# Eight buffers instead of four, and one queue for each operand, in the last matrix product of a quantized feed-forward layer

### What is the reference?

```python
def bitlinear(x, W, b):
    w_scale = jnp.clip(jnp.mean(jnp.abs(W)), EPS, None)
    Wq = _ste(W, jnp.clip(jnp.round(W / w_scale), -1.0, 1.0) * w_scale)
    x_scale = jnp.clip(jnp.max(jnp.abs(x), axis=-1, keepdims=True), EPS, None)
    xq = _ste(x, jnp.clip(jnp.round(x * (QB / x_scale)), -QB - 1.0, QB) * (x_scale / QB))
    return jnp.einsum('bnd,hd->bnh', xq, Wq) + b
...
h = bitlinear(x, W1, b1)                  # 2048 tokens x 1024 -> 4096 per core
h = jax.nn.gelu(h, approximate=False)
return bitlinear(h, W2, b2)               # 4096 -> 1024
...
x = x + gb * _L0_ffn_ref(h, ...)
```

### What does the change do?

The four buffers of each operand become eight. For the activation slices the eight are the lower half and the upper half of tensor X; for the weights, MB and W1Q, which hold nothing needed here any more, join M1 and RB. Each slice has its own semaphore out of eight. Every activation slice is now issued by SyncE and every weight slice by ScalarE. The first eight loads of a group wait for the last matmul of the group before, where the first four did.

```diff
-    H1Q2 = [XS(0, 2048), XS(2048, 4096), XS(4096, 6144), XS(6144, 8192)]
-    W2R = [M1[:, 0:1024], M1[:, 1024:2048], RB[:, 0:1024], RB[:, 1024:2048]]
+    H1Q2 = [XS(i * 2048, (i + 1) * 2048) for i in range(8)]
+    W2R = [M1[:, 0:1024], M1[:, 1024:2048], RB[:, 0:1024], RB[:, 1024:2048],
+           MB[:, 0:1024], MB[:, 1024:2048], W1Q[:, 0:1024],
+           W1Q[:, 1024:2048]]
...
             for kc in range(HC):
-                pp = kc % 4
-                srd = ["sRDa", "sRDb", "sW1a", "sW1b"][pp]
+                pp = kc % 8
+                srd = ["sRDa", "sRDb", "sW1a", "sW1b",
+                       "sW2", "sW2b", "sW2c", "sW2d"][pp]
                 wv = []
-                if kc < 4:
+                if kc < 8:
                     wv = [("sMM", last_mm)]
                     if gi == 1:
                         wv += [("sH1a", p.cnt["sH1a"]),
                                ("sH1b", p.cnt["sH1b"])]
-                elif (gi, kc - 4) in mm_vals:
-                    wv = [("sMM", mm_vals[(gi, kc - 4)])]
-                heng = "sync" if kc % 2 == 0 else "scalar"
-                weng = "scalar" if kc % 2 == 0 else "sync"
-                p.on(heng, lambda E, kc=kc, pp=pp: E.dma_start(
-                    out=H1Q2[pp], in_=h1qsp[kc]), wait=wv, inc=(srd, 16),
-                    dma=True)
-                p.on(weng, lambda E, kc=kc, pp=pp: E.dma_start(
+                elif (gi, kc - 8) in mm_vals:
+                    wv = [("sMM", mm_vals[(gi, kc - 8)])]
+                p.on("sync", lambda E, kc=kc, pp=pp: E.dma_start(
+                    out=H1Q2[pp], in_=h1qsp[kc]), wait=wv, inc=(srd, 16))
+                p.on("scalar", lambda E, kc=kc, pp=pp: E.dma_start(
                     out=W2R[pp], in_=w2qsp[kc]), wait=wv, inc=(srd, 16),
                     dma=True)
```

### Where does the old version spend its time?

One profiled execution on the slowest core, in us unless ns is written; L12 is line 12 of the kernel. 1 busy time (PEld: TensorE's weight loads), 2 busy tenths in 40 slices (PEclk: granted clock), 3 DMA queues, 4 the chain that ended last, 5 costly groups with the idle time before them and its releaser, 6 DMA issues.

```text
span 2626.6 us, 14779 instructions; the slowest of 8 cores (2604.8 to 2626.6 us)
## 1 busy us (share of the span) xinstructions
PE 930.2 (35%) x3428; PEld 337.4 (13%) x3428; DVE 1413.3 (54%) x1180; ACT 529.0 (20%) x452; POOL 191.0 (7%) x180
## 2 busy tenths in 40 slices
PE   0682342654543010047777200101111011174754
PEld 0110011221220000013333000000000000021221
DVE  1000033335534658876666765999999999601011
ACT  0213322413333221113232102121121211000000
POOL 0001000101000000023232110000000000000000
PEclk9895566777776555579989655555555565597977
DMA  6765300101000000012322661212112121196975
GB/s 203 264 224 192 144 0 24 49 33 39 24 24 32 0 0 0 0 64 99 110 104 81 221 186 48 80 40 80 56 64 80 40 80 54 66 303 204 306 238 182
DMA packets 71846, 265.45 MB, mean 101 GB/s; under 512 B 7632, under 2 KB 8016, under 8 KB 64336
## 3 DMA queue, kind: packets, MB, share of 16 engines
q1 hardware_dynamic: 36896, 142.62, 16.2%
q0 software_dynamic: 18304, 67.12, 6.9%
q10 hardware_dynamic: 16560, 54.77, 6.2%
HBM read 214.15 MB, written 50.33 MB: 101 GB/s over the span
## 4 chain that ended last, share of the span: by engine, by line
DVE 48%; DMA 18%; PE 13%; ACT 10%; issue 8%; DVEq 2%; POOL 1%; ACTq 1%; SPq 0%; POOLq 0%
DVE X L100 21%; DVE Hh L100 12%; DVE SC L100 7%; PE PB L734 6%; DMA X<-h1qsp 4%; DMA SC<-w2T 3%; PE PB L1335 3%; ACT X L100 2%; DVE M L100 2%; PE PB L306 2%; ACT SC L100 2%; DMA RB<-w2qsp 2%; DMA out_img<-SC 2%; DMA WSTG<-w2T 2%; ACT WSB L100 2%
## 5 line engine op out<-in xcount | busy, mean ns | idle before, releaser
L100 DVE TENSOR_TENSOR SC<-PB,BS 128x512 f32<-128x512 f32 x160 | 110.7, 692 | 313.0 <-PE PB L1335 238.2
L734 PE MATMUL PB<-Hh,WSB 128*128 128x512 bf16 x768 | 189.3, 413 | 190.0 <-POOLq L56 132.9
L100 DVE TENSOR_TENSOR X<-X 128x2048 bf16<-128x2048 bf16 (+1 forms) x120 | 206.8, 1723 | 15.5 <-DVE X L100 2.2
L1052 PE MATMUL PB<-Hh,W1Q 128*128 128x512 bf16 x512 | 126.3, 410 | 227.3 <-POOLq L56 193.7
L1292 PE MATMUL PB<-Hh,M 128*128 128x512 bf16 x128 | 45.9, 538 | 305.4 <-DVEq L56 305.4
L100 DVE TENSOR_SCALAR X<-X 128x2048 bf16<-128x2048 bf16 (+1 forms) x145 | 139.0, 959 | 24.2 <-DVE Hh L100 4.9
L100 ACT ACTIVATE X<-X 128x4096 bf16<-128x4096 bf16 (+1 forms) x24 | 73.2, 3048 | 372.4 <-DVEq L56 371.4
L1292 PE MATMUL PB<-X,RB 128*128 128x512 bf16 x128 | 48.1, 558 | 280.8 <-DVEq L56 280.8
L100 ACT ACTIVATE X<-SC,CPF 128x512 bf16<-128x512 f32 x128 | 92.4, 722 | 216.6 <-DVEq L56 214.4
L1335 PE MATMUL PB<-X,M 128*128 128x512 bf16 x384 | 95.4, 395 | 111.3 <-DMA M<-w2qsp 99.4
L1052 PE MATMUL PB<-Hh,RB 128*128 128x512 bf16 x512 | 121.0, 397 | 30.9 <-DVEq L56 30.8
(11 more groups left out here) (172 smaller groups left out, 1468.1 us busy)
## 6 DMA issues: line engine op xcount, KB each, us to landing
X<-h1qsp SPq DMA_DIRECT2D x48, 512.0 KB, 6.2
X<-h1qsp ACTq DMA_DIRECT2D x48, 512.0 KB, 7.4
SC<-w1T POOLq DMA_DIRECT2D x32, 512.0 KB, 5.9
WSTG<-w1T SPq DMA_DIRECT2D x32, 512.0 KB, 3.5
h1sp<-X POOLq DMA_DIRECT2D x32, 512.0 KB, 3.0
WSTG<-wmodT SPq DMA_DIRECT2D x6, 2048.0 KB, 11.3
SC<-wmodT SPq DMA_DIRECT2D x12, 1024.0 KB, 9.5
SC<-w2T SPq DMA_DIRECT2D x12, 1024.0 KB, 7.4
```

Source lines behind the costliest of these rows:

```text
L100: ins = f(*a, **k)
L734: E.matmul(PB[pp + gi][:, :], WSB[:, gi * 1024 + k * 128: gi * 1024 + (k + 1) * 128], ntile(Hh, k, j), start=(k == 0), stop=(k == KC - 1)),
L1052: E.matmul(PB[jp][:, :], w1q[hc % 4][:, k * 128:(k + 1) * 128], ntile(Hh, k, j), start=(k == 0), stop=(k == KC - 1)),
```

### What were the times without the change?

| what | value |
|---|---|
| time, median of 2 runs | 2626.85 us (2622.29 to 2631.41) |
| profiled execution, its own time | 2628.22 us |
| its span (slowest core, core 7) | 2626.6 us |
| spans of the 8 cores | 2604.8 to 2626.6 us |
| busy: PE, DVE, ACT, POOL | 930.2, 1413.3, 529.0, 191.0 us |
| start of groups 1, 2, 3 (first matmul of each) | 2303.5, 2411.2, 2518.5 us |
| loads of `h1qsp`: 48 on SyncE, 48 on ScalarE, median from issue to landing | 6.2 us, 7.4 us |

### What happened to the run time?

Change in run time: -0.85%.

The changed kernel takes 2606.25 us (median of 11 runs, 2602.34 to 2612.87) where the kernel before took 2629.01 us in the same comparison (median of 10, 2622.29 to 2637.4). The ratio is 0.9915, 95% interval 0.99 to 0.9929: 22.8 us or 0.9% faster. The forecast was 2597 us (range 2583 to 2618), 30 us faster. Executions of such a program fall into a fast and a slow state, and all medians and ratios here are of fast ones.

The account below looks back on a forecast made before the run. Transfers were taken to bound groups 1 to 3 (DMA 94% busy, 313 GB/s). Per group, 8.4 us for bytes plus some 2 for the dip less 0.5 for stores, three times 9.9, gave 30 us: 2597 us, range 2583 to 2618.

Parts of the forecast that it names:

- The groups shrink by 8.4 us for the bytes and 2 us for the dip at the start: Groups 1 to 3, last matrix product: 2.6 MB more prefetched saves 8.4 us; back-to-back weight loads filling the 255 GB/s dip, some 2.
- The extra prefetch costs the stores 0.5 us a group: Vector work between groups: extra prefetch meets the output stores, for which VectorE already waits 2.03 us at a time; 0.5 us off.
- three times 9.9 us: Predicted net gain for three groups of the last matrix product, after the store cost: 30 us in all.
- TensorE sets a floor of 62.6 us a group: Matmuls of a group: 5.9 plus 30 times 1.89 us; loads that never lag return at most 13.5 us a group, 40 in all.
- The case for slower: Eight slices in flight queue with stores: each store's wait grows 2 us over eight stores, group rate 313 to 300 GB/s; near 2640 us.

### Why was the prediction right, and which terms were off?

**Main cause: fetch moved ahead of the groups, into vector work that goes on anyway.** The last matrix product reads 768 KB for every slice, in three groups of 32 slices. From ScalarE's first weight load to the last matmul of a group the kernel before needed 79.6 us for the 23.6 MB it had not yet asked for, 297 GB/s; the changed kernel needs 71.1 us for 21.0 MB, 295 GB/s. The rate is the same and there is less to fetch, because eight activation slices (4.2 MB) and not 1.6 MB of slices are fetched while VectorE empties the banks. The windows of both kernels over that stretch and the gap before it (busy of PE, PEld, DVE, ACT, POOL, then PEclk, DMA share, GB/s), the kernel before on core 7:

```profile
2380.20:2406.90 26.70, 0.00 (x0) 0.00 (x0) 10.39 (x15) 6.50 (x8) 3.79 (x7) 0.59 0.36 125
2406.90:2487.50 80.60, 62.16 (x256) 23.53 (x256) 0.69 (x1) 0.00 (x0) 0.54 (x1) 0.94 0.92 297
```

and the kernel after on core 2:

```profile
2369.10:2400.30 31.20, 0.00 (x0) 0.00 (x0) 10.38 (x15) 6.50 (x8) 3.78 (x7) 0.58 0.56 192
2400.30:2471.00 70.70, 60.17 (x256) 24.25 (x256) 0.69 (x1) 0.00 (x0) 0.54 (x1) 0.94 0.92 301
```

The DMA engines are 0.92 busy in both long windows; the change shows in their length and in the 0.56 instead of 0.36 of the gap.

**"The groups shrink by 8.4 us for the bytes and 2 us for the dip at the start" held in kind and was somewhat large in size.** They went from 75.5 to 66.8 us, 8.7 us and not 10.4, and the dip (255 GB/s in the first 10 us of a group) became 306 GB/s, 0.5 MB more in 10 us or 1.6 us at 313 GB/s. A kernel with eight buffers and split queues, but only as much prefetch as before, tells depth and bytes apart. From the first weight load to the last matmul it took 77.8 us, where the kernel before took 79.6 and the changed one 71.1: 1.8 us for the depth and 6.7 for the bytes, not 8.4. Gap and group together took 104.4 us there, 107.1 before and 101.7 in the changed kernel, so the bytes are worth 2.7 us net of what they cost in the gap, and the depth 2.7. By the times the bytes weigh more: that kernel came to a ratio of 0.9976 (0.9953 to 1.0) to the kernel before, the changed one to 0.9915.

**"The extra prefetch costs the stores 0.5 us a group" is the term that failed.** It costs 2.8 us or so: VectorE's waits for stores in a gap grew from 5.4 to 8.3 us, nearly all of it in the wait for the first store (2.7 us before and 5.3 after, medians over all cores and gaps; 2.03 and 6.14 us on the cores whose timelines are shown). That store is issued 3.6 us after the last matmul, when eight loads have been issued ahead of it or beside it. It isn't the burst as such: with the slices asked for one by one, as VectorE finishes each bank, the first wait fell to 2.08 us on the core shown, two others rose to 2.4, the first matmul came 5.37 us after the first weight load instead of 3.76, and the kernel took 2606.13 us, no less. I had taken the one wait of 2.03 us as a price that hardly grows, though 1.6 MB of prefetch ran beside it and the change brings 4.2.

**The sum.** Predicted were three times 9.9 us, 30 us; what the timelines give is three times 8.7 us for the groups less three times 2.6 us for the gaps, 18.3 us, so the forecast was 11 us over the gain that the traces show in these groups (17.3 us when groups and gaps are added up core by core, from 321.4 to 304.1 us at the median core). The median core of the profiled executions agrees: 2617.7 to 2598.4 us, 19.3 us. The slowest core, which makes the time, gained 3.5 us more than that, 22.8 us. The cores spread less after the change, and not in that one execution alone (8.9 us from median to slowest before, 6.3 after): over 29 executions of the kernel before the slowest core lay 14.3 us behind the median core, over 12 of the changed kernel 7.4 us. The two sets were not run side by side, and why the spread shrank was not tested. No term of the forecast had it, so that part of the agreement is luck; without it the time would still lie in the range.

**"TensorE sets a floor of 62.6 us a group" was wrong, and didn't enter the sum.** I had added rows of eight matmuls that show 1.89 us. Those include the last matmul's own duration (379 ns); in an unbroken stream sixteen start every 3.45 us, 216 ns each, and a group with nothing to wait for takes 57.5 us, as the changed kernel with 64 KB weight loads shows. The Trainium skill's page "TensorE: Matmul & The Clock Gate" (Wait — 56ns, not 53.3ns?) has 215.7 ns from start to start at 512 columns once the array is warm. The trace agrees with 215.8 (3.453 us by 16). The same page also gives about 131 ns for a stream of weight loads and matmuls at 512 columns (Back-to-back issue gap); this is such a stream, and the trace does not bear that figure out.

**The split of the queues is not a cause by itself.** Four buffers with all activation slices on SyncE and all weights on ScalarE took 2631.93 us (ratio 1.0005, 0.9982 to 1.0028). The Trainium skill says in "DMA: Bandwidth & Descriptors", Issuing engines are not separate DMA queues: transfers from any issuing engine run on the same 16 DMA engines and interleave. This run fits that. What the split does, by the order of the program, is to let SyncE prefetch without ScalarE's activations ahead of it: eight buffers with the old queues, where 3.1 MB can be fetched ahead, took 2619.34 us (ratio 0.9961, 0.9937 to 0.9985), about half of the gain. No run has the split alone varied at eight buffers and equal prefetch.

**The case for slower** (loads and stores queue behind each other and the groups' rate falls to 300 GB/s, 2640 us) had the right mechanism for the gap and the wrong one for the group: the store waits grew by 2.8 us a gap and not 16, and the rate in the group's main part was 317 GB/s. Its sum was off too: 16 us for the stores and 2.9 us for 21 MB at 300 and not 313 GB/s, less the 10.4 us won, are 8.5 us a group, and 2652 us in all.

### What carries over to other kernels?

When loads bound a stage and the DMA engines idle in the stage before it, what counts is how many bytes are asked for before the stage begins: divide the rest by the measured rate, from the first load that couldn't be early to the last matmul, and expect the stores that share the idle stage to wait longer than before (here 8.3 us a gap and not 5.4). Deeper buffers with no more bytes ahead gave less here: 2.7 us of the 5.4 us that a group with its gap shrank, and under a third of the gain by the times (ratio 0.9976 beside 0.9915). Look first for bytes that nobody reads: loading only the 256 weight columns in use gave the unchanged kernel 1.3% (ratio 0.987), one and a half times what the buffers did (0.9915), and both together 1.8% (0.9819). Take TensorE's floor from start to start in an unbroken stream, not from the busy time of a short one.

### What did the runs show of the hardware?

- The rate in the groups hardly depends on how the loads are issued: 289 to 303 GB/s in six kernels with four or eight buffers, one or two roles for the queues. In the gap, short slices (0.3 us) of the DMA view go higher: 382 to 437 GB/s on core 2 in the changed kernel, from 8.4 to 12 us after the last matmul of group 1. The Trainium skill's "HBM Reference" (Specifications (TRN2)) has about 425 GB/s for a core that streams alone and about 358 for each of two that share a domain. The high slices lie around the first figure, the groups stay under the second, and no run here had a core alone.
- Between a stream of loads and one store the split is not even. The 12 us after the last matmul of group 1 in the changed kernel, by queue (packets, MB, share of 16 engines), q1 SyncE's loads and q0 the stores:

```profile
q1 hardware_dynamic: 739, 2.72, 74.7%
q0 software_dynamic: 140, 0.49, 10.0%
...
out_img<-SC POOLq DMA_DIRECT2D x2, 256.0 KB, 7.8
```

  Only two stores, 0.52 MB, were issued in these 12 us, so it is their time that shows the split: a store of 256 KB then takes 7.8 us from issue to landing, where 2.8 us is the median over all stores of the kernel before.
- Fewer bytes did not run at the same rate. At 576 KB a slice, four buffers kept 260 GB/s going, where 768 KB a slice had 297. The landing time of a load is one possible cause. The size of the transfers is another: on the cores looked at, the 64 KB weight loads took 4.1 us of the 16 DMA engines' time per MB (14.3% of 60 us for 2.10 MB), the 256 KB ones 3.1 us (35.1% of 45 us for 5.05 MB). No run tells the two apart.
